# A graph layer's node table split into three bf16 parts, and one edge group in 14 picked by matmul instead of one in 20

## The chip, the cores and the metric

The kernel runs on one core of a Trainium2 chip. The metric is the device time of one execution in microseconds, lower is better. The time of a kernel is the median of its runs; a profiled execution has a time of its own.

## What is computed

A graph network layer on 6250 nodes of 128 channels and 200,000 edges. `src` and `dst` are the ends of each edge, `dst` is sorted.

```python
h = relu(layernorm(x))
e = concat([h[src], edge_attr], axis=1) @ w1.T + b1       # 200000 x 128
e = elu(batchnorm(e, bn1_w, bn1_b))                       # over all edges
s = segment_sum(e, dst); cnt = segment_sum(1, dst)
agg = s / max(cnt, 1)
out = concat([h, agg], axis=1) @ w2.T + b2
return x + elu(batchnorm(out, bn2_w, bn2_b))
```

All of it is float32.

## The kernel before, in words

The node part of the first product is made once: P = h @ (left half of w1).T, a table of 49 tiles of 128 nodes. It stays in SBUF (`x_sb`, where x lay before) and is stored to HBM (`p_table`). For an edge, P[src] is then added to the product of its attributes.

The edges go in 391 groups of 512 (128 partitions by K = 4 edges). This is the edge stage, and all engines are written out step by step for it, one step for each group:

- SP (L415 to L485) loads the attributes three groups at a time, stores the finished pre-activations z three at a time (L425, behind a wait for them), loads rows of `src` for picked groups (L434), and fetches 16 single rows of P in every chunk of three groups (`fetch_rows`, L447), which make up one of the four pieces of 15 groups (`BY_ROWS`).
- POOL (L619 to L639) gathers P[src] for each regular group by four indirect DMAs (L623), three for a group of `BY_ROWS`. A ring of 12 groups of buffers lets it run ahead; it waits every third group for PE's `g_turned`.
- PE (L756 to L817) transposes the next group's attributes (L762), multiplies the blocks of picked groups that are due (L796), counts destinations with bf16 matmuls of 48 columns (L804), multiplies the attributes by w1 (L773, for a picked group L770), and transposes the gathered rows (L788).
- ACT copies the transposed attributes (L965) and the product with its bias (L974), and spreads the source numbers of a picked group (L980).
- DVE (L1175 to L1190) adds counts to a table (L1173), makes the one-hots for the counts (L1157), adds the gathered rows (L1132), makes the one-hot blocks that PE needs in the next step (L1139), and takes statistics (L1124).

A picked group does not use the gather. For each of the 49 tiles of the table DVE compares the group's 512 source numbers (spread by ACT to PSUM, f32) with the tile's node numbers, which gives a 128x512 f32 one-hot matrix, and PE multiplies the tile by it and accumulates all 49 in one PSUM bank; the product with the attributes is added in the same bank. `blocks_of` spreads the 49 blocks of a picked group over the GAP - 1 steps before it. `RING` is the number of one-hot matrices that may exist at once; DVE waits for PE's `node_hot_used` before it writes over one. With GAP = 20 there are 19 picked groups (22, 42, ..., 382).

After the edge stage comes a second pass over all edges (batch norm, ELU, sums by destination in windows of 48 nodes, L656, L832, L843, L1219) and the node stage (L693, L907, L908, L1316, L1329).

Of the kernel before, what the change touches and what calls it, by code (L numbers as in the profile page):

```python
# [20 lines left out]

F32 = mybir.dt.float32
BF16 = mybir.dt.bfloat16
I32 = mybir.dt.int32
U32 = mybir.dt.uint32
ALU = mybir.AluOpType
ACT = mybir.ActivationFunctionType
# [3 lines left out]
P = 128  # L31
K = 4
GE = P * K
U = 12
H = 3
# [8 lines left out]
BN_EPS = 1e-5  # L44
LT = 7
ACT_TILES = 3
GAP = 20
RING = 10
EDGE_BANKS = 2


def wait(eng, sem, value):

    if isinstance(value, int) and value <= 0:
        return
    eng.wait_ge(sem, value)
# [11 lines left out]
def gnn_kernel(nc, x, src, dst, edge_attr, w1, b1, bn1_w, bn1_b, w2, b2, bn2_w, bn2_b, out):  # L68
    N, C = x.shape
    E = edge_attr.shape[0]  # L70
    assert C == P
    NT = -(-N // P)
    NP = NT * P
    N_LAST = N - (NT - 1) * P
    LTURNS = NT // LT
# [9 lines left out]
    BLK = -(-GROUPS // P)  # L85
    B_ROWS = FULL - (BLK - 1) * P
    TAIL_E = TAIL_ROWS * K
    PICKED = range(GAP + 2, LOOPED, GAP)
    REGULAR = GROUPS - len(PICKED)
    assert FULL not in PICKED and PICKED[-1] < LOOPED  # L90

# [48 lines left out]
    with ExitStack() as ctx:  # L140
# [3 lines left out]
        def sem(name):  # L144
            return ctx.enter_context(nc.semaphore(name))
# [17 lines left out]

        agg = sb("agg", [P, 2, TABLE])
        agg_flat = agg[:, :, :].rearrange("p a n -> p (a n)")
        node_hot = agg[:, 0, 0:RING * GE].rearrange("p (r e) -> p r e", e=GE)
        src_all = agg[:, 0, RING * GE:(RING + 2) * GE].bitcast(I32).rearrange("p (r e) -> p r e", e=GE)
        assert (RING + 2) * GE <= TABLE
        node_id = sb("node_id", [P, NT])

        src_idx = sb("src_idx", [P, GROUPS, K], I32)
# [43 lines left out]
        ratio_buf = edge_buf[:, 0:U3, :]  # L215
        res_buf = edge_buf[:, U3:2 * U3, :]
        node_buf = g_buf[:, 0:U3, :]

        x_st = [e_buf[:, b:b + 2, :].rearrange("p a b -> p (a b)")[:, 0:LT * P] for b in (0, 2)]
        ln_st = g_buf[:, 0, 0:NT * 6].rearrange("p (t f) -> p t f", f=6)  # L220
# [46 lines left out]
        q_saved = sem("q_saved")  # L267
        g_turned = sem("g_turned")
        picked_saved = sem("picked_saved")
        src_row_in = [sem(f"src_row_in{b}") for b in range(2)]  # L270
# [71 lines left out]
        src_bank = ps[:, 7, :]  # L342
        win_bank = [ps[:, 6 + b, :] for b in range(2)]
        iota_row = ps[:, 5, 0:WIN]

# [42 lines left out]
        def _(sp):  # L388
# [45 lines left out]
            def load_sources(j):  # L434

                n = PICKED[j]
                wait(sp, src_ready, j - 1)
                sp.dma_start(src_all[:, j % 2, :], src[n * GE:(n + 1) * GE].partition_broadcast(P)).then_inc(src_row_in[j % 2], 16)

            row_src = src[0:FULL * GE].rearrange("(g p k) -> g k p", p=P, k=K)  # L440

# [27 lines left out]
            for c in range(CHUNKS):  # L469
                load_edges(c)  # L470
                fetch_rows(c, 0)
                if c == 1:
                    load_bases()
                    sp.wait_ge(idx_kept, 3 * BLK)
                    load_sources(0)
                    load_sources(1)
                for j in range(2, len(PICKED)):
                    if (PICKED[j] - GAP) // H - 4 == c:
                        load_sources(j)
                if c >= 2:  # L480
                    store_z(c - 2)
                fetch_rows(c, 1)
# [221 lines left out]
        def _(pe):  # L704
# [86 lines left out]
            def pick_rows(order, j, a):  # L791

                if a == 0:
                    wait(pe, picked_saved, j)
                pe.wait_ge(node_hot_ready, order + 1)
                pe.matmul(pick_bank, x_sb[:, a, :], node_hot[:, order % RING, :],  # L796
                          start=(a == 0), stop=False).then_inc(node_hot_used, 1)

            def window_counts(n):
                rows = rows_of(n)  # L800
# [123 lines left out]
        def _(act):  # L924
# [50 lines left out]

            def spread_sources(j):

                act.wait_ge(src_row_in[j % 2], 16 * (j // 2 + 1))
                wait(act, node_hot_ready, j * NT)
                act.activation(src_bank.rearrange("p (k g) -> p k g", k=K),  # L980
                               src_all[:, j % 2, :].rearrange("p (g k) -> p k g", k=K), ACT.Copy).then_inc(src_ready, 1)

            act.wait_ge(vec_in, 16 * 6)
            keep_eT(0)
            for n in range(GROUPS):
                if n + 1 < GROUPS:
                    keep_eT(n + 1)
                keep_z(n)
                for j, g in enumerate(PICKED):
                    if n == g - GAP - 1:  # L990
                        spread_sources(j)
# [67 lines left out]
        def _(dve):  # L1059
# [116 lines left out]
            for n in range(GROUPS + 1):  # L1176
                if n > 0:
                    add_counts(n - 1)
                if n + 1 < GROUPS:
                    count_hot(n + 1)  # L1180
                if n > 0 and n - 1 not in PICKED:
                    add_gathered(n - 1)
                for block_next in blocks_of(n + 1):
                    match_nodes(*block_next)
                if n > 0:
                    statistics(n - 1)
                if n == LOOPED + 1:
# [201 lines left out]
```

## Time and profile before

| | us |
|---|---|
| median of 3 runs | 2401.62 |
| lowest and highest run | 2397.74, 2404.41 |
| profiled execution, its own time | 2405.2 |
| its span | 2403.4 |

The span is the time from the first to the last instruction that the profile shows; the execution's own time has the little that lies around it. In the profile PE is TensorE's matmuls, PEld its weight loads, DVE VectorE, ACT ScalarE, POOL GpSimd, SP the engine that issues most transfers. A line such as L623 is a line of the kernel. Times of a row are busy time and the mean of one instruction; "idle before" is the time in which the engine stood still just before such instructions, with what ended it, and "issue" is idle time that nothing in the profile explains. Matmuls are pipelined and their ends are modelled.

### The profile page before, as it was taken

The numbers are of one execution on the slowest core, as the hardware profiler recorded it, in microseconds if no ns is written. First come the engines' busy times: TensorE is split into PE (matmuls) and PEld (weight loads), VectorE is DVE, ScalarE is ACT, GpSimd is POOL, SyncE is SP. The second block draws the span as 40 slices with busy tenths as digits, with TensorE's granted clock in tenths as the row PEclk, the third lists the DMA queues.
The fourth block names the chain that finished last, engine by engine and source line by source line (L and its number), as shares of the span: only waits on it lengthen the run. The fifth ranks groups of instructions, "written<-read, shape, count | busy, mean of one in ns | idle before, by whom it ended". The sixth has DMA issues, their size and how long they took to land.

```text
span 2403.4 us, 48109 instructions
## 1 busy us (share of the span) xinstructions
PE 2132.1 (89%) x12449; PEld 1276.8 (53%) x12449; DVE 1749.5 (73%) x3479; ACT 830.9 (35%) x1280; POOL 1666.6 (69%) x1729
## 2 busy tenths in 40 slices
PE   5998998988989888989888888898897699999996
PEld 5544444444444444544444444444444488888883
DVE  6776767766767767767676777676766688888886
ACT  5322222222323222322222222232222255555554
POOL 5777777777777777777777777777777555555542
PEclk8999999999999999999999999999999699999997
DMA  7555555555545555555555555555555577777741
GB/s 190 172 176 159 176 163 172 172 163 163 176 158 177 176 159 173 166 159 177 171 163 163 172 169 171 159 176 176 160 168 164 186 257 252 252 252 254 244 165 54
DMA packets 176101, 429.80 MB, mean 179 GB/s; under 512 B 36954, under 2 KB 64986, under 8 KB 175911
## 3 DMA queue, kind: packets, MB, share of 16 engines
q1 hardware_dynamic: 128488, 330.91, 40.4%
q0 software_dynamic: 47136, 96.53, 15.5%
q8 instruction: 67, 1.10, 0.2%
q14 instruction: 122, 1.00, 0.1%
q10 hardware_dynamic: 288, 0.26, 0.0%
HBM read 318.71 MB, written 108.86 MB: 178 GB/s over the span
## 4 chain that ended last, share of the span: by engine, by line
POOL 56%; PE 22%; issue 19%; DMA 1%; DVE 1%; ACT 1%; DVEq 0%; POOLq 0%; SPq 0%; ACTq 0%
POOL edge_buf L623 55%; PE ps L843 8%; PE ps L832 8%; PE ps L853 2%; PE ps L796 1%; DMA edge_buf<-p_table,src_idx 1%; PE ps L907 1%; PE ps L773 0%; PE ps L908 0%; PE ps L788 0%; DVE edge_buf L1063 0%; PE ps L762 0%; DMA x_sb<-in_x 0%; ACT edge_buf L1048 0%; PE ps L770 0%
## 5 line engine op out<-in xcount | busy, mean ns | idle before, releaser
L623 POOL DMA_INDIRECT edge_buf<-p_table,src_idx x1473 | 1396.2, 948 | 459.0 <-issue 446.9
L796 PE MATMUL ps<-agg,x_sb 128*128 128x512 f32 x1862 | 877.8, 604 | 6.2 <-ACT edge_buf L974 6.2
L1139 DVE TENSOR_SCALAR agg<-ps,node_id 128x512 f32<-128x512 f32 x931 | 644.3, 743 | 2.1 <-ACT ps L980 2.1
L974 ACT ACTIVATE edge_buf<-ps,vecs 128x512 f32<-128x512 f32 x391 | 268.5, 687 | 1024.0 <-PE ps L773 1015.3
L1132 DVE TENSOR_TENSOR edge_buf<-edge_buf,ps 128x512 f32<-128x512 f32 x372 | 255.6, 687 | 442.8 <-PE ps L788 281.7
L796 PEld LDWEIGHTS ps<-agg,x_sb 128*128 128x128 f32 x1862 | 333.8, 195 | 292.6 <-issue 255.1
L773 PE MATMUL ps<-edge_buf,wT 128*128 128x512 f32 x744 | 414.5, 639 | 0.0
L788 PE MATMUL ps<-ident,edge_buf 128*128 128x128 f32 x1473 | 235.7, 283 | 195.5 <-DMA edge_buf<-p_table,src_idx 194.8
L788 PEld LDWEIGHTS ps<-ident,edge_buf 128*128 128x128 f32 x1473 | 174.0, 143 | 442.4 <-DMA edge_buf<-p_table,src_idx 347.1
L656 POOL TENSOR_SCALAR edge_buf<-edge_buf,bn_k 128x1024 f32<-128x1024 f32 x196 | 234.0, 1194 | 209.3 <-PE ps L832 194.8
L965 ACT ACTIVATE edge_buf<-ps 128x512 f32<-128x512 f32 x391 | 233.3, 597 | 298.8 <-PE ps L762 297.7
L1000 ACT ACTIVATE edge_buf<-ps,minus_one 128x1024 f32<-128x1024 f32 x196 | 217.9, 1112 | 195.2 <-PE ps L832 195.2
L1124 DVE BATCH_NORM_STATS2 stats<-edge_buf 128x6 f32<-128x512 f32 x384 | 262.7, 684 | 0.9 <-ACT edge_buf L974 0.2
L1219 DVE SCALAR_TENSOR_TENSOR edge_buf<-edge_buf,ps 128x1024 f32<-128x1024 f32 x196 | 237.8, 1213 | 18.1 <-ACT edge_buf L1000 12.2
L762 PE MATMUL ps<-ident,edge_buf 128*128 128x128 f32 x1564 | 243.0, 280 | 0.6 <-DVE flag L1106 0.6
L832 PE MATMUL ps<-ident,edge_buf 128*128 128x128 f32 x1564 | 210.4, 279 | 11.4 <-POOL edge_buf L656 9.1
L804 PEld LDWEIGHTS ps<-hot_bf,ones_bf 128*128 128x128 bf16 x1564 | 96.9, 97 | 227.7 <-issue 219.3
L843 PE MATMUL ps<-edge_buf,one_hot 128*64 128x128 f32 x3128 | 217.1, 281 | 0.4 <-DVE one_hot L1157 0.2
L762 PEld LDWEIGHTS ps<-ident,edge_buf 128*128 128x128 f32 x1564 | 190.8, 145 | 13.2 <-issue 11.2
L843 PEld LDWEIGHTS ps<-edge_buf,one_hot 128*64 128x64 f32 x3128 | 169.4, 138 | 33.6 <-issue 32.9
L832 PEld LDWEIGHTS ps<-ident,edge_buf 128*128 128x128 f32 x1564 | 174.8, 143 | 22.8 <-issue 14.9
L1173 DVE TENSOR_TENSOR agg<-agg,ps 128x48 f32 x391 | 76.8, 196 | 97.0 <-PE ps L804 95.0
(104 smaller groups left out, 1068.3 us busy)
## 6 DMA issues: line engine op xcount, KB each, us to landing
edge_buf<-in_edge_attr SPq DMA_DIRECT2D x130, 768.0 KB
z_edges<-edge_buf SPq DMA_DIRECT2D x130, 768.0 KB
edge_buf<-z_edges SPq DMA_DIRECT2D x130, 768.0 KB, 4.3
win_rows<-p_table SPq DMA_DIRECT2D x1920, 0.5 KB
edge_buf<-p_table,src_idx POOLq DMA_INDIRECT x1473
agg<-in_src SPq DMA_DIRECT2D x19, 256.0 KB, 3.4
p_table<-x_sb SPq DMA_DIRECT2D x7, 448.0 KB, 2.8
agg<-inverse_counts SPq DMA_DIRECT2D x31, 101.0 KB, 4.6
```

Source lines behind the costliest of these rows:

```text
L623: pool.indirect_dma_start(out=g_buf[0:rows, r % U, k * C:(k + 1) * C], out_offset=None, in_=p_dram[:, :], in_offset=bass.IndirectOffsetOnA ...
L762: last = pe.transpose(edge_bank[n % EDGE_BANKS][:, k * rows:(k + 1) * rows], e_buf[0:rows, n % EB, k * C:(k + 1) * C], ident[0:rows, 0:rows])
L773: pe.matmul(z_bank[:, 0:edges], wT[:, 1, :], t_buf[:, n % NPS, 0:edges], start=True, stop=True).then_inc(q_ready, 1)
L788: last = pe.transpose(g_bank[r % 2][:, k * rows:(k + 1) * rows], gathered, ident[0:rows, 0:rows])
L796: pe.matmul(pick_bank, x_sb[:, a, :], node_hot[:, order % RING, :], start=(a == 0), stop=False).then_inc(node_hot_used, 1)
L832: last = pe.transpose(pair_bank[q % 2][0:rows, g, k * C:(k + 1) * C], f_buf[:, f + g, k * rows:(k + 1) * rows], ident[:, :])
L843: last = pe.matmul(ps[g * HALF:(g + 1) * HALF, 4, 0:C], one_hot[0:rows, q % NPS, g, k, :], m_buf[0:rows, q % NPS * 2 + g, k * C:(k + 1) * ...
L974: act.activation(z_buf[:, n % EB, 0:edges], bank[:, 0:edges], ACT.Identity, bias=vecs[:, 5:6]).then_inc(saved, 1)
L1124: dve.bn_stats(own, z_buf[:, n % EB, 0:K * rows_of(n)]).then_inc(z_counted, 1)
L1132: dve.tensor_tensor(line, line, g_bank[r % 2][:, 0:edges], ALU.add).then_inc(z_saved, 1)
L1139: dve.tensor_scalar(node_hot[:, order % RING, :], src_bank, node_id[:, a:a + 1], None, ALU.is_equal).then_inc(node_hot_ready, 1)
L1219: dve.scalar_tensor_tensor(out=edges, in0=edges, scalar=1.0, in1=ps[0:rows, b:b + groups, :], op0=ALU.min, op1=ALU.max).then_inc(elu_ready, 1)
```

## The change

The table is split into three bf16 parts whose sum is exactly the f32 value: the high part is the value rounded to bf16, the middle part is the rest rounded, the low part is what is left. The split is made in the first 14 steps of the edge stage, one of seven chunks of 896 columns in every two steps: ACT copies the high part (`split_high`), DVE subtracts it in place (`split_rest`), ACT copies the middle part (`split_mid`), DVE subtracts into the low part (`split_low`). The parts lie in the space of the table itself and in the still unused sums (`agg`).

The source numbers of a picked group are spread to SBUF as 16-bit integers in two buffers, instead of to PSUM as f32, and the row of `src` that they come from has one buffer instead of two. The one-hot matrices are bf16. PE multiplies each one-hot by three parts, with three bf16 matmuls of 512 columns instead of one in f32. GAP goes from 20 to 14 and RING from 10 to 6. The first picked group is 28, so there are 26 picked groups (28, 42, ..., 378); each has its 49 blocks spread over the 13 steps before it. Two groups of `BY_ROWS` move by one, since the old ones are picked now.

```diff
-GAP = 20
-RING = 10
+GAP = 14
+RING = 6
...
-    PICKED = range(GAP + 2, LOOPED, GAP)
+    SPLIT_STEPS = 2 * LTURNS
+    PICKED = range(SPLIT_STEPS + GAP, LOOPED, GAP)
...
-        node_hot = agg[:, 0, 0:RING * GE].rearrange("p (r e) -> p r e", e=GE)
+        node_hot = sums_bf[:, NT * C + 2 * LC:NT * C + 2 * LC + RING * GE].rearrange("p (r e) -> p r e", e=GE)
...
             def load_sources(j):
 
                 n = PICKED[j]
-                wait(sp, src_ready, j - 1)
-                sp.dma_start(src_all[:, j % 2, :], src[n * GE:(n + 1) * GE].partition_broadcast(P)).then_inc(src_row_in[j % 2], 16)
+                wait(sp, src_ready, j)
+                sp.dma_start(src_all, src[n * GE:(n + 1) * GE].partition_broadcast(P)).then_inc(src_row_in, 16)
...
-                for j in range(2, len(PICKED)):
-                    if (PICKED[j] - GAP) // H - 4 == c:
+                for j in range(1, len(PICKED)):
+                    if (PICKED[j] - GAP) // H - 3 == c:
                         load_sources(j)
...
                 pe.wait_ge(node_hot_ready, order + 1)
-                pe.matmul(pick_bank, x_sb[:, a, :], node_hot[:, order % RING, :],
-                          start=(a == 0), stop=False).then_inc(node_hot_used, 1)
+                if order == 0:
+                    pe.wait_ge(low_ready, LTURNS)
+                for i, part in enumerate(parts_of(a)):
+                    last = pe.matmul(pick_bank, part, node_hot[:, order % RING, :], start=(a == 0 and i == 0), stop=False)
+                last.then_inc(node_hot_used, 1)
...
-                act.activation(src_bank.rearrange("p (k g) -> p k g", k=K),
-                               src_all[:, j % 2, :].rearrange("p (g k) -> p k g", k=K), ACT.Copy).then_inc(src_ready, 1)
+                act.activation(src_16[:, j % 2, :].rearrange("p (k g) -> p k g", k=K),
+                               src_all.rearrange("p (g k) -> p k g", k=K), ACT.Copy).then_inc(src_ready, 1)
+
+            def split_high(i):
+
+                wait(act, low_ready, i)
+                act.activation(high_parts(i)[0], x_sb[:, i * LT:(i + 1) * LT, :].rearrange("p t c -> p (t c)"), ACT.Copy).then_inc(high_ready, 1)
+
+            def split_mid(i):
+
+                act.wait_ge(rest_ready, i + 1)
+                act.activation(high_parts(i)[1], x_sb[:, i * LT:(i + 1) * LT, :].rearrange("p t c -> p (t c)"), ACT.Copy).then_inc(mid_ready, 1)
...
-                dve.tensor_scalar(node_hot[:, order % RING, :], src_bank, node_id[:, a:a + 1], None, ALU.is_equal).then_inc(node_hot_ready, 1)
+                dve.tensor_scalar(node_hot[:, order % RING, :], src_16[:, j % 2, :], node_id[:, a:a + 1], None, ALU.is_equal).then_inc(node_hot_ready, 1)
+
+            def split_rest(i):
+
+                chunk = x_sb[:, i * LT:(i + 1) * LT, :].rearrange("p t c -> p (t c)")
+                dve.wait_ge(high_ready, i + 1)
+                dve.wait_ge(p_out, 16 * LTURNS)
+                dve.tensor_tensor(chunk, chunk, high_parts(i)[0], ALU.subtract).then_inc(rest_ready, 1)
+
+            def split_low(i):
+
+                chunk = x_sb[:, i * LT:(i + 1) * LT, :].rearrange("p t c -> p (t c)")
+                dve.wait_ge(mid_ready, i + 1)
+                dve.wait_ge(rest_ready, i + 1)
+                dve.tensor_tensor(low_part[:, i * LC:(i + 1) * LC], chunk, high_parts(i)[1], ALU.subtract).then_inc(low_ready, 1)
...
                 if n > 0:
                     statistics(n - 1)
+                if n < SPLIT_STEPS:
+                    (split_rest, split_low)[n % 2](n // 2)
```

## Rows read from the trace of the kernel before

**Rows 1.** The head of the page and its first part.

```profile
span 2403.4 us, 48109 instructions
...
PE 2132.1 (89%) x12449; PEld 1276.8 (53%) x12449; DVE 1749.5 (73%) x3479; ACT 830.9 (35%) x1280; POOL 1666.6 (69%) x1729
```

**Rows 2.** The chain that ended last, by engine, from the page.

```profile
POOL 56%; PE 22%; issue 19%; DMA 1%; DVE 1%; ACT 1%; DVEq 0%; POOLq 0%; SPq 0%; ACTq 0%
```

**Rows 3.** Line L623 alone: its durations, its idle time, who waited for it.

```profile
L623 POOL DMA_INDIRECT edge_buf<-p_table,src_idx x1473: 898/944/1241, 39.4 to 1883.4; - x185
...
  issue: 446.9, 1466
...
  PE ps L788: 1.8, 6
...
  PEld ps L788: 347.1, 209
```

**Rows 4.** Timeline, the first and the last gather (start, us).

```profile
39.37 1.24 POOL L623 DMA_INDIRECT edge_buf<-p_table,src_idx  x1 [10.25 <-ACT src_idx L933]
...
1883.42 0.90 POOL L623 DMA_INDIRECT edge_buf<-p_table,src_idx  x1 [0.31 <-issue]
```

**Rows 5.** Timeline of PE, 72.66 to 81.39 us.

```profile
72.66 0.60 PE L788 MATMUL ps<-ident,edge_buf 128*128 128x128 f32 x4
...
73.53 1.88 PE L796 MATMUL ps<-agg,x_sb 128*128 128x512 f32 x4
75.25 0.26 PE L804 MATMUL ps<-hot_bf,ones_bf 128*128 128x48 bf16 x4
...
76.30 0.60 PE L788 MATMUL ps<-ident,edge_buf 128*128 128x128 f32 x4
...
77.17 2.74 PE L796 MATMUL ps<-agg,x_sb 128*128 128x512 f32 x6
...
80.79 0.60 PE L788 MATMUL ps<-ident,edge_buf 128*128 128x128 f32 x4
```

**Rows 6.** The stretch 60 to 1860 us: busy time by engine, clock, DMA share, GB/s.

```profile
60.00:1860.00 1800.00, 1601.11 (x7170) 853.02 (x7168) 1262.00 (x2452) 509.78 (x789) 1361.92 (x1438) 0.98 0.53 168
```

**Rows 7.** Groups by line and shape: busy us, mean ns, idle before.

```profile
L1139 DVE TENSOR_SCALAR agg<-ps,node_id 128x512 f32<-128x512 f32 x931 | 644.3, 743 | 2.1 <-ACT ps L980 2.1
...
L1124 DVE BATCH_NORM_STATS2 stats<-edge_buf 128x6 f32<-128x512 f32 x384 | 262.7, 684 | 0.9 <-ACT edge_buf L974 0.2
L1132 DVE TENSOR_TENSOR edge_buf<-edge_buf,ps 128x512 f32<-128x512 f32 x371 | 255.1, 688 | 441.1 <-PE ps L788 280.0 <-ACT edge_buf L974 160.3 <-issue 0.4
...
L1157 DVE TENSOR_TENSOR hot_bf<-rel_dst,iota 128x192 bf16<-128x192 f32 x390 | 137.8, 354 | 0.4 <-issue 0.4
...
L1173 DVE TENSOR_TENSOR agg<-agg,ps 128x48 f32 x391 | 76.8, 196 | 97.0 <-PE ps L804 95.0 <-issue 1.3
...
L946 ACT ACTIVATE x_sb<-ps 128x896 f32<-128x896 f32 x7 | 6.4, 912 | 2.4 <-PE ps L737 2.4
...
L980 ACT ACTIVATE ps<-agg 128x512 f32<-128x512 int32 x19 | 20.6, 1086 | 0.0
...
L804 PE MATMUL ps<-hot_bf,ones_bf 128*128 128x48 bf16 x1560 | 102.6, 185 | 17.5 <-DVE agg L1173 10.4 <-DVE hot_bf L1157 7.1
...
L796 PEld LDWEIGHTS ps<-agg,x_sb 128*128 128x128 f32 x1862 | 333.8, 195 | 292.6 <-issue 255.1 <-DVE agg L1139 26.6 <-ACT edge_buf L974 10.8
```

**Rows 8.** Lines L1097, L1316 and L1329 alone: duration min/median/max ns, first and last start.

```profile
L1097 DVE TENSOR_SCALAR agg<-agg,dmin x4: 481/482/486, 36.0 to 37.1; 128x512 f32<-128x512 f32 x4
...
L1316 DVE SCALAR_TENSOR_TENSOR edge_buf<-agg,edge_buf x13: 252/1551/1751, 2348.3 to 2373.0; 128x512 f32<-128x512 f32 x12, 128x106 f32<-128x106 f32 x1
...
L1329 DVE SCALAR_TENSOR_TENSOR edge_buf<-edge_buf x13: 260/693/694, 2380.5 to 2397.1; 128x512 f32<-128x512 f32 x12, 128x106 f32<-128x106 f32 x1
```

**Rows 9.** Who waited for whom: PE for one-hots, SP for z.

```profile
PEld ps L796 <- DVE agg L1139: 26.6, 98, 0.5
...
SPq L425 <- DVE edge_buf L1132: 565.3, 124, 17.1
```

More of the change, by code:

```diff
@@ L23 @@
 BF16 = mybir.dt.bfloat16
+I16 = mybir.dt.int16
 I32 = mybir.dt.int32
@@ L165, in gnn_kernel @@
         agg_flat = agg[:, :, :].rearrange("p a n -> p (a n)")
-        node_hot = agg[:, 0, 0:RING * GE].rearrange("p (r e) -> p r e", e=GE)
-        src_all = agg[:, 0, RING * GE:(RING + 2) * GE].bitcast(I32).rearrange("p (r e) -> p r e", e=GE)
-        assert (RING + 2) * GE <= TABLE
+        LC = LT * P
+        x_bf = x_sb[:, :, :].rearrange("p t c -> p (t c)").bitcast(BF16)
+        sums_bf = agg[:, 0, :].bitcast(BF16)
+        low_part = sums_bf[:, 0:NT * C]
+        first_parts = sums_bf[:, NT * C:NT * C + 2 * LC]
+        node_hot = sums_bf[:, NT * C + 2 * LC:NT * C + 2 * LC + RING * GE].rearrange("p (r e) -> p r e", e=GE)
+        src_from = (NT * C + 2 * LC + RING * GE) // 2
+        src_all = agg[:, 0, src_from:src_from + GE].bitcast(I32)
+        src_16 = agg[:, 0, src_from + GE:src_from + 2 * GE].bitcast(I16).rearrange("p (b e) -> p b e", e=GE)
+        assert src_from + 2 * GE <= TABLE
         node_id = sb("node_id", [P, NT])
@@ L217, in gnn_kernel, with high_parts, parts_of @@
         node_buf = g_buf[:, 0:U3, :]
+        def high_parts(i):
+            home = first_parts if i == 0 else x_bf[:, (i - 1) * 2 * LC:i * 2 * LC]
+            return home[:, 0:LC], home[:, LC:2 * LC]
+        def parts_of(a):
+            t = a % LT * P
+            high, mid = high_parts(a // LT)
+            return high[:, t:t + P], mid[:, t:t + P], low_part[:, a * P:(a + 1) * P]
         x_st = [e_buf[:, b:b + 2, :].rearrange("p a b -> p (a b)")[:, 0:LT * P] for b in (0, 2)]
@@ L269, in gnn_kernel @@
         picked_saved = sem("picked_saved")
-        src_row_in = [sem(f"src_row_in{b}") for b in range(2)]
+        src_row_in = sem("src_row_in")
+        high_ready = sem("high_ready")
+        mid_ready = sem("mid_ready")
+        rest_ready = sem("rest_ready")
+        low_ready = sem("low_ready")
         src_ready = sem("src_ready")
@@ L341, in gnn_kernel @@
         cnt_bank = ps[:, 6, 0:WIN]
-        src_bank = ps[:, 7, :]
         win_bank = [ps[:, 6 + b, :] for b in range(2)]
@@ L475, in _ @@
                     load_sources(0)
-                    load_sources(1)
-                for j in range(2, len(PICKED)):
-                    if (PICKED[j] - GAP) // H - 4 == c:
+                for j in range(1, len(PICKED)):
+                    if (PICKED[j] - GAP) // H - 3 == c:
                         load_sources(j)
@@ L976, in spread_sources @@
             def spread_sources(j):
-                act.wait_ge(src_row_in[j % 2], 16 * (j // 2 + 1))
-                wait(act, node_hot_ready, j * NT)
-                act.activation(src_bank.rearrange("p (k g) -> p k g", k=K),
-                               src_all[:, j % 2, :].rearrange("p (g k) -> p k g", k=K), ACT.Copy).then_inc(src_ready, 1)
+                act.wait_ge(src_row_in, 16 * (j + 1))
+                wait(act, node_hot_ready, (j - 1) * NT)
+                act.activation(src_16[:, j % 2, :].rearrange("p (k g) -> p k g", k=K),
[6 more added lines that the diff above has]
+                act.activation(high_parts(i)[1], x_sb[:, i * LT:(i + 1) * LT, :].rearrange("p t c -> p (t c)"), ACT.Copy).then_inc(mid_ready, 1)
             act.wait_ge(vec_in, 16 * 6)
@@ L988, in _ @@
                 keep_z(n)
+                if n < SPLIT_STEPS:
+                    (split_high, split_mid)[n % 2](n // 2)
                 for j, g in enumerate(PICKED):
@@ L1186, in _ @@
                     statistics(n - 1)
+                if n < SPLIT_STEPS:
+                    (split_rest, split_low)[n % 2](n // 2)
                 if n == LOOPED + 1:
```

## The prediction

> **What bounds the kernel now.** I read the page first: PE is busy for 89% of the span and POOL for only 69% [rows 1], which alone would name PE. The chain that ended last says otherwise: POOL holds 56% of it, PE 22% and 19% is "issue" [rows 2]. POOL's work in the long edge stage is the gathers of L623. So next comes L623 by itself [rows 3]: 1473 gathers, 944 ns each by the median, 446.9 us of "issue" between them (1466 gaps, 0.30 us each), and only 1.8 us of waiting for PE. The reader is to see that POOL never waits for anybody from the first gather to the last: it starts at 39.37 and ends at 1883.42 + 0.90 = 1884.32 [rows 4], which is 1845.0 us for 1473 gathers, 1.2525 us each. A regular group of four gathers costs POOL 5.01 us, a picked one nothing. PE on the other hand waits for gathered rows (347.1 us ahead of L788's loads [rows 3]). The edge stage, some 1,850 of 2,403 us, lasts as long as POOL has gathers to issue. What PE and DVE need in it matters only up to that pace.
>
> What PE needs is seen where it is behind and waits for nothing: early in the stage its L788 groups start at 72.66, 76.30 and 80.79 [rows 5]. The step with two blocks (L796 x4) took 3.64 us, the one with three (x6) 4.49, so a block costs 0.85 us and the rest of a step 4.49 - 2.55 = 1.94. Three-block steps are the largest now, 4.49 against POOL's 5.01. The granted clock was 0.98 over this stage [rows 6], so nearly all of it ran at 2.4 GHz.
>
> **The change, part by part.**
>
> *POOL.* Picked groups are 22, 42, ... 382 before (19) and 28, 42, ... 378 after (26). There are still 15 groups with one piece on SP's row transfers (two of them move by one group). Gathers: 365 x 4 - 15 = 1445 against 1473, so 28 fewer at 1.2525 us: **-35.1 us** on the path. Nothing moves ahead of the gathers in POOL's queue.
>
> *PE.* A block becomes three 16-bit passes of 512 columns. The f32 block is two passes of 0.43 us, 0.83 ns a column, two cycles at 2.4 GHz. The only 16-bit matmuls of the trace are L804's with 48 columns: four take 0.26 us [rows 5], one alone 185 ns [rows 7], so each further one 0.025 us, 0.52 ns a column with the fixed share of a short pass in it. Ends for a 512-column pass: 0.213 us (one cycle a column, half the f32 pass; an estimate) and 0.27 (L804's rate). I take 0.213, as the fixed share of a 48-column pass shrinks on 512. A block is then 0.64 us (0.80 at the other end). Forty-nine blocks go over 13 steps, ten with four and three with three: 10 x (1.94 + 2.56) + 3 x (1.94 + 1.92) + about 1.5 for the picked step (no gathered transposes) = 58.1 us for 14 groups. POOL needs 52 x 1.2525 = 65.1, less 0.7 for the row transfers: 64.4. PE stays hidden with 10% to spare, as now (11 x 4.49 + 8 x 3.64 + 1.5 = 80.0 against some 94). If that cover went, every us per cycle would cost 26 us. The Trainium skill (TensorE: Matmul & The Clock Gate, Back-to-back issue gap) gives columns / 2.4 plus 2.5 ns for a warm pass, 216 ns here; with it the 14 groups would take 58.5 us on PE, and the trace's f32 passes are twice that length.
>
> The weight loads triple, one per pass. They are hidden today: loads of 195 ns [rows 7] lie under passes of 0.43. Price 0 while a load is shorter than a 0.213 pass; the other end, all of it exposed, is 0.585 a block, and I come back to it as a rival.
>
> *DVE.* L1139 (743 ns, source in PSUM) becomes the same comparison with a 16-bit source in SBUF and a 16-bit output. The nearest row is L1097 [rows 8], the same operation on 512 f32 elements from SBUF: 482 ns, which I take; the upper end is 743. A four-block step: 0.688 + 0.684 + 0.354 + 0.196 [rows 7] + 4 x 0.482 = 3.85 us, or 4.89 at the upper end, both under 5.01: **0 on the path**.
>
> *Ring of 6 for 10.* Four blocks are made one step ahead, so at most two of them now wait until PE has used blocks of the running step. PE waited 26.6 us for one-hots before [rows 9]; 0.3 us in each of 260 four-block steps would be 78 us, inside PE's spare 6.3 us per cycle (164 in all): 0, ends 0 and 78.
>
> *The split.* Fourteen ACT copies of 896 columns (0.91 each by L946) and fourteen DVE subtractions (0.688 + 384 columns at L1132's rate, about 1.1) come one of each per step in steps 0 to 13, where no block is due any more. DVE waits there for ACT's copy; behind it stand the counts and the sum that PE's next step needs. Such a step is 1.92 + 1.1 on DVE, with the handover about 4 us, under 5.01. Cover gone, 14 x 2 = 28 us at most. DVE's wait for the stored table adds nothing, as no gather lands before it.
>
> *ACT and SP.* Seven more spreads (1.09 us each, L980) on an ACT that is busy 28% of the stage [rows 6]: 0. SP issues seven more row loads, now with one buffer: load j waits until row j - 1 is spread, two steps before SP must issue the next edges. Behind that wait stand a store of z, eight row transfers and those edges. SP waits 565 us for z anyway [rows 9]: 0, and a step (5 us) a pick at worst.
>
> **Sum:** 2405.2 (the profiled execution's own time) - 35.1 = 2370.1. That execution lies 3.6 above the median of the runs, so the forecast for a median is **2367**, -1.4%. A measurement of this kernel can tell 0.3% (7 us) from no change.
>
> **The term that no row shows.** 1274 comparisons a run now read and write SBUF alone, in the form of L1097 and perhaps quicker, while POOL builds gathers. Does POOL lose time by it? Against: L1157 reads two SBUF operands beside the gathers 390 times [rows 7], L1139 writes SBUF 931 times, and the gathers' median is 944 ns with a maximum of 1241 on the first. For: DVE and POOL do get in each other's way elsewhere: L1316 takes 1551 ns by its median beside POOL's products and L1329, the same form with POOL idle, 693 [rows 8]. The L1097 form never ran beside a gather: it ended before the first. Ends: 0 per comparison, and its whole 482 ns whenever a gather is running (0.944 of 1.2525, 75%). I take 0, because the nearest rows are those where a gather itself was the neighbour.
>
> **Rival 1, slower: the comparisons hold up the gathers.** Place: L623. From 28 ns per comparison (35.1 / 1274) the gain is gone. L1139 - L1097 = 261 ns is half a stream of 512 elements; 16-bit operands may halve that again (an assumption), 131 ns. Low price: 131 x 0.75 x 1274 = 125 us, so 2367 + 125 = 2492; high price: 482 x 0.75 x 1274 = 460, so 2827. DVE may be the one that waits instead: 4 x 1.25 + 1.92 = 6.9 us a step, then DVE is the bound, near 2367 + 26 x 10 x 1.9 = 2860. Chance 0.28, half of it up to the low price, as short operations may slip between the writes of a gather.
> The Trainium skill (SBUF — State Buffer, Who interferes with whom) says that a vector operation in a two-port mode and any GpSimd instruction exclude each other for the whole instruction, descriptor writing of POOL's DMAs included, while two SBUF inputs only collide with GpSimd reads. The L1316 and L1157 rows agree with the second half; no run here shows the first, and by it the time would be one of this rival's.
>
> **Rival 2: PE becomes the bound.** At 0.27 us a pass, 14 groups take 10 x 5.14 + 3 x 4.34 + 1.5 = 65.9 us, 1.5 over POOL's 64.4, so 26 x 1.5 = 39 us come back: 2406, no change, 0.07. With a third of the weight loads exposed (0.195 a block on 0.64) a cycle is 67.6, +83, so 2450: 0.06. Against both: passes of 0.43 follow each other without gaps over loads of 0.195.
>
> **Rival 3: the change does only part of it.** If the comparison keeps 743 ns and the short ring makes PE and DVE take turns, some four-block steps run over 5.01 us; 0.05 us on average would be 13 us, 2380. Chance 0.04.
>
> **How the numbers follow.** Forecast 0.55, rival 1 0.28, rival 2 0.07 and 0.06, rival 3 0.04. Faster by over 0.3%: 0.55 + 0.04 = 0.59. Same: 0.07. Slower: 0.28 + 0.06 = 0.34. The forecast's own range is 2357 to 2390 (10 below for run to run, 23 above for waits on the ring and the split). With rival 2 and the lower half of rival 1 it reaches to 2500; above that lies about 0.15.
>
> **What would show it.** Right: 1445 gathers, median near 944 ns, 0.30 of issue, the last one starting near 1848; the comparison, 1274 times, under 0.5 us; PE still waiting for gathered rows; the stages behind the edges unchanged. Rival 1: gathers with a median or gaps above today's, or comparisons of a microsecond. Rival 2: L623 waiting for PE's transposes, and no PE wait for gathers. Wrong altogether: any stage but the edge stage moving by more than 10 us.

## The result and the profile after

The changed kernel takes 2386.72 us (median of 5 runs, 2383.59 to 2387.94), the kernel before 2400.39 us (5 runs, 2397.74 to 2404.41). The ratio is 0.9938, 95% interval [0.9923, 0.9952]: faster by 0.6%. The forecast was 2367. The sign held and the time lies in the range, but 13.7 us were won where 33 to 35 were forecast. The profiled execution took 2387.94 us, 1.2 above its median; its span is 2386.0 against 2403.4 [rows 1], a difference of 17.4, and this is what the traces have to account for.

The head of the page after, its first part, and the chain by engine (as rows 1 and 2):

```profile
span 2386.0 us, 52335 instructions
...
PE 2140.9 (90%) x14381; PEld 1316.7 (55%) x14381; DVE 1540.8 (65%) x3829; ACT 847.1 (36%) x1301; POOL 1649.7 (69%) x1701
...
POOL 57%; issue 19%; PE 17%; DVE 2%; DMA 2%; ACT 2%; DVEq 1%; POOLq 0%; SPq 0%; ACTq 0%
```

POOL still carries the chain. PE has 1932 more instructions and is busy 9 us longer; DVE lost 209 us. The chain goes through neither for most of the span. Now the gathers alone (L645 after is L623 before; as rows 3):

```profile
L645 POOL DMA_INDIRECT edge_buf<-p_table,src_idx x1445: 898/944/1737, 38.9 to 1857.5; - x181
its engine sat idle before it (us, times) until:
  issue: 438.1, 1437
  ACT src_idx L958: 10.2, 1
  PE ps L810: 2.1, 7
who waited for it (us, times):
  PEld ps L810: 263.8, 177
  PE ps L810: 134.6, 114
```

There are 28 gathers fewer, as forecast, with the same median of 944 ns, the same 0.30 us between them, and 2.1 us of waiting for PE (1.8 before). But the longest one is now 1737 ns (1241 before), and the last one starts at 1857.5 where the forecast had 1848. The median does not show what happened; the mean does. The group of L623 in the page before, and that of L645 after (busy us, mean ns, idle before):

```profile
L623 POOL DMA_INDIRECT edge_buf<-p_table,src_idx x1473 | 1396.2, 948 | 459.0 <-issue 446.9
```

```profile
L645 POOL DMA_INDIRECT edge_buf<-p_table,src_idx x1445 | 1379.3, 955 | 450.5 <-issue 438.1
```

The mean rose from 948 to 955 ns. Summed over all gathers, what lies above 944 ns was 5.7 us before and is 15.3 us after. Where it comes from is seen in the timeline (start us, duration us, engine, line, operation), first at 69 us, in the stretch of the split:

```profile
69.12 1.09 DVE L1183 TENSOR_TENSOR x_sb<-x_sb 128x896 f32<-128x896 f32 x1 [1.37 <-ACT x_sb L1011]
69.67 1.36 POOL L645 DMA_INDIRECT edge_buf<-p_table,src_idx  x1 [0.30 <-issue]
...
71.34 0.94 POOL L645 DMA_INDIRECT edge_buf<-p_table,src_idx  x1 [0.30 <-issue]
...
87.13 1.09 DVE L1183 TENSOR_TENSOR x_sb<-x_sb 128x896 f32<-128x896 f32 x1 [1.73 <-ACT x_sb L1011]
...
87.30 1.74 POOL L645 DMA_INDIRECT edge_buf<-p_table,src_idx  x1 [0.30 <-issue]
```

A gather that starts while one of the split's subtractions (L1183, both operands in SBUF) is running is stretched until 0.82 us after the subtraction's end: 69.67 + 1.36 = 71.03 against 69.12 + 1.09 = 70.21, and 87.30 + 1.74 = 89.04 against 88.22. The next gather, beside no such operation, takes 0.94 again. All 13 gathers that start under one of the 14 subtractions end 0.815 to 0.820 us after it.

For every gather, its excess over 944 ns is put to the DVE operation that was running when it started (where two overlap, the one begun last), and added up:

```
DVE operation at the gather's start     before    after
count one-hots (L1157, now L1208)        6.1 us    6.8 us
split subtractions (L1183, L1190)         -        4.9 us
comparisons (L1139, now L1176)          -0.3 us    3.9 us
all gathers, negative excess included    5.7 us   15.3 us
```

The count one-hots, also with two SBUF operands, did the same before the change, to 49 gathers by over 30 ns. Of the 265 gathers after that start under a comparison, 43 are longer by over 30 ns. One of them, with its comparison:

```profile
1641.10 0.35 DVE L1176 TENSOR_SCALAR agg<-agg,node_id 128x512 bf16<-128x512 int16 x1
...
1641.20 1.07 POOL L645 DMA_INDIRECT edge_buf<-p_table,src_idx  x1 [0.30 <-issue]
```

It too ends 0.82 us after the operation it started under (1642.27 against 1641.45). Which gathers are held depends on the moment at which they start: of the 173 that start in a comparison's first 80 ns none is, and of the 39 that start at least 90 ns into one and at least 160 ns before its end all are.

So the profiled difference: 28 gathers fewer, -35.0; longer gathers, +9.6; the first gather 0.5 earlier, -0.5; from the last gather's start to the second pass 9.98 us where it was 8.10, +1.9; the second pass 462.0 us where it was 455.5, **+6.5**; the node stage 56.4 both times. The sum is -17.5, against 17.4 in the spans. The second pass is code that the diff does not touch, and TensorE's clock does not explain it: the granted clock was 0.98 in this pass both times, with 22.0 us at 1.2 GHz before and 21.7 after. Its first vector operation per step (L1219 before, L1272 after), alone in the trace before and after (us in total, times):

```profile
L1219 DVE SCALAR_TENSOR_TENSOR edge_buf<-edge_buf,ps x196: 676/1215/1223, 1895.9 to 2340.9; 128x1024 f32<-128x1024 f32 x195, 80x512 f32<-80x512 f32 x1
...
  issue: 5.8, 30
```

```profile
L1272 DVE SCALAR_TENSOR_TENSOR edge_buf<-edge_buf,ps x196: 676/1216/1223, 1871.9 to 2323.4; 128x1024 f32<-128x1024 f32 x195, 80x512 f32<-80x512 f32 x1
...
  issue: 9.9, 30
```

The same operation with the same duration, but once in every turn of the loop (six steps) VectorE issues it 0.33 us after its predecessor and not 0.19 after. PE pays for it further on. Its wait for POOL, before and after (us in total, times, longest):

```profile
PE ps L832 <- POOL edge_buf L656: 9.1, 3, 4.6
```

```profile
PE ps L857 <- POOL edge_buf L678: 13.7, 32, 4.6
```

Three waits have become 32, one more in nearly every turn.

### The profile page after: what moved, and what is told of

The parts are those of the page before. It is cut to its first block, busy times and chain, and to the rows that moved or that the text cites. A ratio compares the mean times of both kernels' runs of the same rounds, so it can differ in the third digit from the quotient of the medians.

```text
span 2386.0 us, 52335 instructions
## 1 busy us (share of the span) xinstructions
PE 2140.9 (90%) x14381; PEld 1316.7 (55%) x14381; DVE 1540.8 (65%) x3829; ACT 847.1 (36%) x1301; POOL 1649.7 (69%) x1701
## 3 DMA queue, kind: packets, MB, share of 16 engines
q0 software_dynamic: 46240, 94.69, 13.8%
## 4 chain that ended last, share of the span: by engine, by line
POOL 57%; issue 19%; PE 17%; DVE 2%; DMA 2%; ACT 2%; DVEq 1%; POOLq 0%; SPq 0%; ACTq 0%
POOL edge_buf L645 54%; PE ps L857 8%; PE ps L868 5%; POOL edge_buf L678 3%; PE ps L878 1%; DMA edge_buf<-p_table,src_idx 1%; PE ps L795 1%; PE ps L932 1%; PE ps L933 0%; PE ps L821 0%; DVE edge_buf L1100 0%; DVEq L1283 0%; DMA x_sb<-in_x 0%; PE ps L810 0%; ACT edge_buf L1085 0%
## 5 line engine op out<-in xcount | busy, mean ns | idle before, releaser
L645 POOL DMA_INDIRECT edge_buf<-p_table,src_idx x1445 | 1379.3, 955 | 450.5 <-issue 438.1
L821 PE MATMUL ps<-agg,x_sb 128*128 128x512 bf16 x2184 | 651.5, 380 | 0.0
L1169 DVE TENSOR_TENSOR edge_buf<-edge_buf,ps 128x512 f32<-128x512 f32 x365 | 250.7, 687 | 509.2 <-ACT edge_buf L999 255.6
L821 PE MATMUL ps<-agg 128*128 128x512 bf16 x1638 | 542.5, 381 | 10.3 <-ACT edge_buf L999 9.8
L1176 DVE TENSOR_SCALAR agg<-agg,node_id 128x512 bf16<-128x512 int16 x1274 | 405.6, 374 | 15.4 <-PE ps L821 10.1
L821 PEld LDWEIGHTS ps<-agg,x_sb 128*128 128x128 bf16 x2184 | 214.2, 98 | 194.6 <-issue 1.4
L821 PEld LDWEIGHTS ps<-agg 128*128 128x128 bf16 x1638 | 158.7, 98 | 199.0 <-ACT edge_buf L999 16.1
L1272 DVE SCALAR_TENSOR_TENSOR edge_buf<-edge_buf,ps 128x1024 f32<-128x1024 f32 x196 | 238.0, 1214 | 21.7 <-ACT edge_buf L1037 11.7
L857 PE MATMUL ps<-ident,edge_buf 128*128 128x128 f32 x1564 | 210.7, 279 | 17.2 <-POOL edge_buf L678 13.7
```

What stands on the lines that cost most here:

```text
L645: pool.indirect_dma_start(out=g_buf[0:rows, r % U, k * C:(k + 1) * C], out_offset=None, in_=p_dram[:, :], in_offset=bass.IndirectOffsetOnA ...
L821: last = pe.matmul(pick_bank, part, node_hot[:, order % RING, :], start=(a == 0 and i == 0), stop=False)
L857: last = pe.transpose(pair_bank[q % 2][0:rows, g, k * C:(k + 1) * C], f_buf[:, f + g, k * rows:(k + 1) * rows], ident[:, :])
L1169: dve.tensor_tensor(line, line, g_bank[r % 2][:, 0:edges], ALU.add).then_inc(z_saved, 1)
L1176: dve.tensor_scalar(node_hot[:, order % RING, :], src_16[:, j % 2, :], node_id[:, a:a + 1], None, ALU.is_equal).then_inc(node_hot_ready, 1)
```

## The experiments

All of them were timed against runs of the kernel before on the same chip. Their second passes, gathers' excess and tails are read from their traces in the way shown above. Differences to the changed kernel's 2386.72 us go across chips; the kernel before took 2400.39 to 2402.29 us on them.

**The second pass: does the place of the loop in VectorE's program matter?** The diff lengthens VectorE's program ahead of the loop by 364 instructions. Two kernels only move it, one the loop of the changed kernel, one that of the kernel before:

```diff
 # after, and the same with 108 in before
+            for _ in range(148):
+                dve.engine_nop()
             dve.wait_ge(x_first, 16)
             layer_statistics(0)
```

> The changed kernel with 148 empty vector instructions put at the head of the vector program, where it waits for the first load; nothing else. The changed kernel has 364 more vector instructions ahead of the second edge pass than the old one, and 148 more make that 512. Theory A, code position: the 6.5 us that the second edge pass takes more (462.0 against 455.5 us) come from where the vector loop lies in the program, seen as 328 against 195 ns ahead of the first L1272 of each loop turn; with 148 more that gap is back near 195 ns, the pass near 455.5 us and the time near 2380 us. Rival B, something the change did to the data or the transfers of the second pass: the gap stays 328 ns, the pass 462 us and the time 2387 us. The gathers keep their extra of about 15 us over 944 ns each under both.

> The old kernel with 108 empty vector instructions at the same place, which puts its vector loop at the same place in a block of 256 instructions as in the changed kernel (364 = 256 + 108). Theory A, code position: the gap ahead of the first L1219 of a turn goes from 195 to about 328 ns, the second pass from 455.5 to about 462 us, the time from 2400 to about 2407 us. Rival B: no change, 2400 us.

The changed kernel with 148 no-operations more took 2382.97 us (ratio 0.991 [0.9894, 0.9927]), its second pass 455.0 us. The kernel before with 108 more took 2410.26 (1.0032 [1.0021, 1.0043]), its second pass 460.6. The first vector operation's idle time, in the changed kernel moved:

```profile
L1274 DVE SCALAR_TENSOR_TENSOR edge_buf<-edge_buf,ps x196: 676/1215/1223, 1874.6 to 2319.1; 128x1024 f32<-128x1024 f32 x195, 80x512 f32<-80x512 f32 x1
...
  issue: 5.8, 30
```

and in the kernel before, moved:

```profile
L1221 DVE SCALAR_TENSOR_TENSOR edge_buf<-edge_buf,ps x196: 675/1216/1223, 1896.2 to 2346.2; 128x1024 f32<-128x1024 f32 x195, 80x512 f32<-80x512 f32 x1
...
  issue: 8.3, 30
```

So the second pass's 6.5 us are not work of the change: no-operations that run at the start of the kernel, some 1,800 us ahead of the loop, take them away from the changed kernel, and bring 5.1 into the kernel before. The median of the first kernel gained only 3.8 us over the changed one, as its gathers happened to start under DVE's operations more often (excess 18.4 against 15.3 us). The clock does not make the difference in the changed kernel, whose second pass had 21.7 us at 1.2 GHz, and 21.5 when moved. In the kernel before it had 22.0, and 13.8 when moved, so that the 5.1 may have come out too low. The numbers of no-operations were chosen so that the loop stands at the same count modulo 256 as in the other kernel. The Trainium skill (Runtime: NRT & Kernel Launch, Instruction fetch mechanics) says that an engine's program is refilled in blocks of 256 instructions and that a taken branch out of the blocks at hand has to fetch its target. The runs fit that, but do not single it out: at the same place modulo 256 the moved kernel before has 0.28 us a turn and the changed one 0.33.

**The split: its subtractions or its mere time?** The subtractions get their second operand from PSUM, where ACT copies it in halves of 448 columns; DVE does the same arithmetic, in twice as many pieces:

```diff
+                act.wait_ge(high_sb, i + 1)
+                for h in range(2):
+                    act.activation(part_bank[h], high_parts(i)[0][:, h * HC:(h + 1) * HC], ACT.Copy).then_inc(high_ready, 1)
...
-                dve.tensor_tensor(chunk, chunk, high_parts(i)[0], ALU.subtract).then_inc(rest_ready, 1)
+                for h in range(2):
+                    dve.wait_ge(high_ready, 2 * i + h + 1)
+                    half = chunk[:, h * HC:(h + 1) * HC]
+                    dve.tensor_tensor(half, half, part_bank[h], ALU.subtract).then_inc(rest_ready, 1)
```

> The changed kernel with the second operand of the 14 split subtractions in PSUM: ACT copies the high and the middle part there as well, in halves of 448 columns, and DVE subtracts from there, 28 instructions of about 0.6 us with one SBUF operand instead of 14 of 1.09 us with two. Theory A, a vector operation with two SBUF operands holds up a gather that starts under it: the gathers between 55 and 125 us lose their extra of 5.0 us (0.4 before the change), the last gather starts about 4.6 us earlier, the time is near 2382 us. Rival B, the split delays the gathers in some other way (its waits, ACT's copies): the extra stays near 5 us or grows, 2387 us or more. The one-hot comparisons' part (3.8 us) and the second pass are as in the changed kernel, unless the place of the code moves the second pass by some us.

2377.81 us, ratio 0.9895 [0.9878, 0.9911], 8.9 below the changed kernel. In the spans (10.2 us shorter) the gathers' excess between 55 and 125 us accounts for 4.8: it fell from 4.97 to 0.15 (before: 0.36). The excess under the count one-hots rose by 1.7, the stretch behind the last gather took 2.3 less, the second pass 3.0 and the node stage 1.6 less; for the last three the edit gives no reason. The second pass ran at 1.2 GHz for only 8.4 us here and the node stage for 31.0 (21.7 and 32.5 in the changed kernel), which may be part of it; no run shows it by itself. So 4.8 of the 8.9 us are shown to be the split's operands. The timeline of this kernel at 72 us:

```profile
72.47 1.15 DVE L1196 TENSOR_TENSOR x_sb<-x_sb,ps 128x448 f32<-128x448 f32 x2 [2.99 <-ACT ps L1019]
72.68 0.95 POOL L650 DMA_INDIRECT edge_buf<-p_table,src_idx  x1 [0.30 <-issue]
...
73.84 0.35 DVE L1223 TENSOR_TENSOR hot_bf<-rel_dst,iota 128x192 bf16<-128x192 f32 x1
73.93 1.07 POOL L650 DMA_INDIRECT edge_buf<-p_table,src_idx  x1 [0.30 <-issue]
```

A gather that starts 0.21 us into a subtraction with one operand in PSUM (the line joins two of them) takes 0.95. The next one starts 0.09 us into a count one-hot with both in SBUF and takes 1.07. DVE is as busy in both cases; what counts is where the second operand lies.

**Without the split: one group in 14 with f32.** The kernel before, with the picks of the changed one (28, 42, ...):

```diff
-GAP = 20
+GAP = 14
...
-    PICKED = range(GAP + 2, LOOPED, GAP)
+    PICKED = range(2 * LTURNS + GAP, LOOPED, GAP)
```

> The old kernel with GAP = 14 and the 26 picked groups of the changed one (28 to 378), f32 table and one-hots as before, RING 10: more picks without the split. Theory, from the prediction's steps: a step with four f32 blocks takes PE 1.94 + 4 x 0.85 = 5.3 us against 5.01 for POOL, fourteen groups 68.4 us against 64.4, so PE becomes the bound: 35 us of gathers less but 26 x 4.0 = 104 us of PE more, near 2470 us; POOL then waits for PE's transposes. Rival, PE has slack elsewhere and the picks alone bring the gain: near 2370 us. DVE also needs 4.6 to 4.9 us in such a step.

2483.01 us, ratio 1.033 [1.0313, 1.0348]. The chain by engine and POOL's waits at the gathers:

```profile
PE 86%; POOL 4%; issue 4%; DVE 3%; ACT 2%; DMA 1%; DVEq 1%; POOLq 0%; SPq 0%; ACTq 0%
```

```profile
L623 POOL DMA_INDIRECT edge_buf<-p_table,src_idx x1445: 896/944/1241, 39.1 to 1931.3; - x181
its engine sat idle before it (us, times) until:
  issue: 416.7, 1367
  PE ps L788: 109.5, 77
```

With f32 blocks PE needs 69.3 us for 14 groups (from the first pass of one pick to that of the next, 25 times), by the prediction's terms 13 x 1.94 + 49 x 0.85 + 1.5 = 68.4, and POOL waits for it. From the first gather to the second pass that is 72.6 us more than in the kernel before, for the 69 expected; another 7.1 are in the second pass, whose loop stands at another place here too. The 16-bit parts are what makes 14 possible.

**The split without more picks.** The changed kernel with one group in 20:

```diff
-GAP = 14
+GAP = 20
```

> The changed kernel with one group in 20 picked (34, 54, ... 374, 18 picks, 4 x 373 - 15 = 1477 gathers, four more than in the kernel before). If the gathers' number sets the edge stage, 32 gathers more than after at 1.2525 us bring it to 2386.7 + 40 = 2427 us, less about 1 us for the 392 comparisons that are left out. So at the old number of picks the 16-bit parts are a loss of some 25 us against the kernel before: 5 for four more gathers, 5 for the split's subtractions, 2.5 for the comparisons, 6.5 for the second pass if the program stays where it is, 2 for the last gather; that sums to 21, 2421. Rival, the split and the comparisons cost nothing and the loss lies with the larger number of picks: 2400 + 5 + 6.5 = 2412 or less.

2423.44 us, ratio 1.009 [1.0072, 1.0107]: slower than the kernel before. Its span is 19.3 longer: four gathers more 5.0, gathers' excess 13.4 for 5.7, 7.7; second pass 461.4 for 455.5, 5.9; tail 0.6. So the theory holds and the rival falls: at about the old number of picks the change is a cost of some 19 us by the spans, 22.5 by the medians (5 of them because picks begin only behind the split), and picking one group in 14 gives 37 for it (2423.44 - 2386.72, for 32 gathers).

**The comparisons: do they hold up gathers?** In the changed kernel the sources are put into PSUM as f32 again, and the comparison reads them there:

```diff
+        src_bank = ps[:, 7, :]
...
-                dve.tensor_scalar(node_hot[:, order % RING, :], src_16[:, j % 2, :], node_id[:, a:a + 1], None, ALU.is_equal).then_inc(node_hot_ready, 1)
+                dve.tensor_scalar(node_hot[:, order % RING, :], src_bank, node_id[:, a:a + 1], None, ALU.is_equal).then_inc(node_hot_ready, 1)
```

> The changed kernel, but the picked edges' sources are spread as f32 into a PSUM bank (as the kernel before did), so that the 1274 comparisons read PSUM and write 16-bit one-hots to SBUF. Theory A, a gather that starts under a comparison of two SBUF operands is held: the gathers' excess over 944 ns under comparisons goes from 3.8 us to below 1, the split's 4.9 and the count one-hots' 6.7 stay, the sum is about 11.5 (15.26 in the changed kernel). The comparison then takes 0.6 to 0.743 us (743 ns in the kernel before), so a step with four blocks takes VectorE up to 1.92 + 4 x 0.74 = 4.9 us of POOL's 5.01, and what is won may be lost in waits: 2383 to 2400 us. Theory B, that excess comes from the matmuls' or the loads' reads of SBUF and not from the comparisons: it stays at 3.8 us.

2383.84 us, ratio 0.9927 [0.9909, 0.9944]. The excess under comparisons went from 3.9 us to below 0.1, so they were the cause. It did little to the time, since the excess under the split's operations (6.6 us) and the count one-hots (7.9) was larger here, by where the gathers happened to begin. Theory B falls. The comparison alone, in this kernel:

```profile
L1177 DVE TENSOR_SCALAR agg<-ps,node_id x1274: 729/742/752, 120.5 to 1792.8; 128x512 bf16<-128x512 f32 x182
```

It takes 742 ns for 347, which makes 1.92 + 4 x 0.742 = 4.89 us a step of POOL's 5.01 by the prediction's terms, and still PE waited for it for only 0.6 us, its loads for 1.1. That also answers rival 3: comparisons of the old duration and the short ring together do not hold this kernel up.

**Everything out of the gathers' way.** The split as above, the count one-hots with their row of numbers in PSUM, and 133 no-operations for the loop's place; PE's counts, which write that same bank, wait for the one-hot after their own. The comparisons stay as the change has them:

```diff
+            dve.tensor_copy(iota_early, iota[:, 0:WIN]).then_inc(iota_moved, 1)
...
-                hot(hot_bf[0:rows, n % NPS, :, :], n, 1, rows, iota[:, 0:WIN]).then_inc(cnt_hot, 1)
+                hot(hot_bf[0:rows, n % NPS, :, :], n, 1, rows, iota_early).then_inc(cnt_hot, 1)
...
-                pe.wait_ge(cnt_hot, n + 1)
+                pe.wait_ge(cnt_hot, min(n + 2, GROUPS))
```

> The split's subtractions and the 390 count one-hots take their second operand from PSUM, and 133 no-operations ahead of VectorE's program put the second pass's loop where it stood in the kernel before. Theory A, a gather is held only where it starts beside a VectorE operation with two SBUF operands: the gathers' excess falls from 15.3 us to about 4 (the comparisons), below the 5.7 of the kernel before; the second pass takes 455.5 us and not 462. Together 11.3 + 6.5 + up to 2 (last gather): about 2367 us, ratio 0.986. Rival, the count one-hots' share is the gathers' own scatter: excess about 10, time about 2373.

2367.15 us, ratio 0.9852 [0.9832, 0.9872]; the four runs lie at 2363.7, 2364.2, 2370.1 and 2371.3, so the median falls between two pairs. The gathers:

```profile
L652 POOL DMA_INDIRECT edge_buf<-p_table,src_idx x1445: 896/944/1241, 39.4 to 1848.1; - x181
```

The longest is again the first one, as before, and the last starts at 1848.1, where the prediction had it. The excess is 5.2 us, 5.4 under comparisons and 0.0 for the 126 gathers that start under count one-hots; the second pass takes 454.6. The rival (the count one-hots' share is scatter) falls.

**How far can it be taken?** The same with one group in 13, and with one in 12 (`GAP` alone, and the no-operations for the loop's place):

> As the kernel with everything in PSUM, with one group in 13 picked (28 picks in place of 26, 8 gathers fewer, 1437). POOL needs 48 x 1.2525 - 0.7 = 59.4 us for a cycle. If TensorE needs 0.69 us a block (the passes of 0.23 us seen in the changed kernel) and 1.94 for the rest of a step, 12 steps with 49 blocks take 12 x 1.94 + 49 x 0.69 + 1.5 = 58.6 us: still hidden, 10 us less than with 14, about 2357 us. If the passes or their loads need 2% more, TensorE becomes the bound and L810's transposes hold the gathers: 0 to 30 us more, 2367 to 2390.

> As the kernel with everything in PSUM and one group in 13, with one in 12 (26, 38, ..., 31 or 30 picks, some 8 to 12 gathers fewer). POOL needs 44 x 1.2525 - 0.7 = 54.4 us for a cycle, TensorE 11 x 1.94 + 49 x 0.69 + 1.5 = 56.7. If POOL still sets the pace: 10 to 15 us less than with 13, 2340 to 2345. If TensorE becomes the bound, as the changed kernel's block of 0.69 us says: 2.3 us a cycle come on top, some 30 x 2.3 = 69 us, about 2410, with waits of the gathers for the transposes. VectorE needs 1.92 + 5 x 0.375 = 3.8 us for a step with five blocks and is no bound.

With 13: **2354.45 us, ratio 0.9803 [0.9786, 0.9819]**, the best of all, 32 us below the changed kernel. That is where the expectation had it (2357): the gathers wait for PE for 2.4 us in all, but the chain is shared now:

```profile
PE 44%; POOL 35%; issue 13%; ACT 3%; DVE 3%; DMA 1%; DVEq 0%; POOLq 0%; SPq 0%; ACTq 0%
```

With 12: 2389.47 us, 0.9945 [0.9928, 0.9961]. PE is the bound, though at a lower price than expected:

```profile
PE 80%; DMA 5%; ACT 3%; issue 3%; DVE 3%; SPq 3%; DVEq 0%; POOL 0%; POOLq 0%; ACTq 0%
```

```profile
L652 POOL DMA_INDIRECT edge_buf<-p_table,src_idx x1429: 892/944/1241, 42.9 to 1858.2; - x179
its engine sat idle before it (us, times) until:
  issue: 423.5, 1389
  PE ps L817: 37.9, 39
```

A cycle of 12 takes PE 55.9 us (mean of 29) where POOL would need 54.4. My expectation of 56.7 had a block at 0.69, which was too long: the timeline of PE in the changed kernel, four blocks of three passes each, shows 0.65.

```profile
341.94 0.60 PE L810 MATMUL ps<-ident,edge_buf 128*128 128x128 f32 x4
...
342.82 0.59 PE L821 MATMUL ps<-agg,x_sb 128*128 128x512 bf16 x2
...
345.41 0.26 PE L829 MATMUL ps<-hot_bf,ones_bf 128*128 128x48 bf16 x4
...
346.45 0.60 PE L810 MATMUL ps<-ident,edge_buf 128*128 128x128 f32 x4
```

From 342.82 to 345.41 are 2.59 us for four blocks, 0.216 a pass. With 0.65 the same sum gives 54.7 for a cycle of 12, so 1.2 us of the measured 55.9 are in none of its terms.

## Why the prediction was wrong in size

**Right.** The bound and its unit: 28 gathers at 1.25 us, -35.0 for -35.1 once the gathers' excess is taken out of the edge stage. PE: a block of 0.648 for the 0.64 taken, the rest of a step 346.45 - 341.94 - 2.59 = 1.92 for 1.94, so PE needs less for 14 groups than POOL's 64.4 (64.7 measured from pick to pick, at POOL's pace). Loads hidden, as PE's passes follow each 0.216 us. The comparison 347 ns by its median for the 482 taken. The ring: PE waits for one-hots 1.0 us on the load side, [rows 9] had 26.6. ACT and SP: SP waits 34.8 us for the spreads, and no gather waits for what stands behind that. Rival 2 was rightly small, but is only two groups away: with one group in 12 PE is the bound.

Some 18 us of the forecast's 35 are missing in the spans: 4.9 and 3.9 us of gathers held under the two new kinds of DVE operation, 0.8 in other gathers, 6.5 in the second pass and 1.9 behind the last gather, less 0.5 at the start. So three terms that were put at 0 were not 0.

**Wrong, first step: "the term that no row shows", taken as 0.** A row did show it. I set the count one-hots L1157 beside the gathers and read from the gathers' median (944) and from their maximum, on the first one, that no gather suffers [rows 3, 7]. A count one-hot of 0.35 us delays a gather by what is left of it less 0.12 us, and only where the gather starts under it. That moves neither the median nor, with 1241 on the first, the maximum; it moves the mean, 948 for 944, which is 5.7 us in 1473 gathers. L1157's row was therefore no sign that two SBUF operands leave a gather alone: it held 49 of them. So the nearest rows were not free, and the new operations beside the gathers had a price: 3.9 us for the 1274 comparisons.

**Wrong, second step: the split "hidden under 5.01".** Its time on DVE was hidden, as said (in the split with PSUM, which keeps DVE as busy, the gathers' excess in that stretch is 0.15 us). What was not priced is what its subtractions do to the gathers that start meanwhile: two SBUF operands for 1.09 us, 14 times. I had them at a duration, and not as neighbours of the gathers: 4.9 us, on the path. The same kind of neighbour stood in rival 1's text, for another operation.

**Wrong, third step: "the stages behind the edges unchanged".** They moved by 6.5 us in the second pass, by the length of the program ahead of a loop, which no row of before could price. The bound that I set for being wrong altogether, 10 us, was not reached. The 1.9 us behind the last gather are not tied to the change: that stretch is 7.7 to 10.4 us in the kernels where POOL is the bound, with the same code. The difference arises ahead of the last transposes, which wait for the gathered rows: the last one starts 6.3 us after the last gather's start, for 4.4 before; from there on it is 3.7 us both times. Why it varies is open.

**Rival 1** had the right mechanism and the wrong size. It charged all comparisons that meet a running gather, 98 ns each by its low price. Measured are 3.9 us / 1274 = 3.1 ns each, for two reasons. A gather is held only if it starts under the comparison, not in its first 80 ns, where 173 of the 265 start, nor in its last 120; and then only by what is left of 347 ns, less 0.12 us. And where a comparison begins half a microsecond into a gather, it is the comparison that waits: the 151 that begin 500 to 600 ns after a gather's start take 515 ns in the mean, up to 558, while those that begin in its first 400 ns take 347. DVE lost 34.5 us to that in all, none of it on the path.

With the first two steps undone as far as they can be and the third put back, the kernel takes 2367.15 us, the forecast's 2367. That it fits so closely is luck in part: the 5.4 us under comparisons remain, the count one-hots' 6 us of before are gone, and no run of this kernel lies within 2.9 us of its median.

## What to carry to other kernels

When one engine's queue sets the time, read the mean of its operations beside the median and the maximum, and for the longest ones look at what the other engines did at that moment: a few microseconds of neighbourhood are in the mean alone. Price every new operation twice, once for its time on its own engine and once as a neighbour of the bound engine's operations; here it was enough to put one operand of each such operation into PSUM. And a change of program length can move a loop that it does not touch: compare the stages behind the change before giving their difference a cause.

## What the runs showed of the hardware that was not expected

A gather of POOL (944 ns) is sensitive to VectorE at its start only. If a vector operation with two SBUF operands is running then, the gather ends 0.82 us after that operation, whatever the operation's length (13 gathers under the split's subtractions, 0.815 to 0.820; the 49 before under count one-hots, 0.812 to 0.833): it loses what is left of the operation, less 0.12. The 13 subtractions that begin 53 to 905 ns into a gather leave it at 940 to 947 ns. With one operand in PSUM the same subtraction costs nothing. The Trainium skill (SBUF — State Buffer, Who interferes with whom) says that a vector operation with two SBUF inputs collides with GpSimd's reads, and infers that it leaves the writing of descriptors alone. The runs fit that, if a gather reads something at its start, which no run shows by itself.

The comparisons of the changed kernel have one tensor operand, in SBUF, and hold a gather by the same rule: the 43 that are held end 0.81 to 0.82 us after their comparison. In the kernel before, where the comparison reads PSUM, none of the 368 gathers that start as far inside one is held. Of vector operations in a two-port mode the same section of the Trainium skill says that whichever engine comes first keeps the other out for the whole instruction. The comparisons, if that is their mode, agree with it for those gathers, and show less at the edges: the 173 gathers that start in a comparison's first 80 ns are not held, and a comparison is held only in a part of a gather, 0.4 to 0.7 us after its start.

The gap ahead of the first vector operation of a loop turn was 0.19, 0.28, 0.30 or 0.33 us by where the loop stands in VectorE's program, in some 30 turns. In the five kernels with 0.19 the loop stands a multiple of 256 instructions from its place in the kernel before, and the second pass takes 453.7 to 455.5 us; in the six others it takes 459.0 to 462.6. What in the chip makes the gap is open.
